# Weight sums re-dealt over two engines, and two operations on the second tile's x moved to GpSimd, in a two-stage attention and feed-forward kernel

## The chip, the cores and the metric

The kernel runs on the 8 cores of one Trainium2 chip. Each core computes 256 of the 2048 rows, in two tiles of 128 rows, and no core talks to another. A time is the device time of the slowest core in microseconds (us). The profile and the trace are of one execution; its times count from the first instruction of the core shown. TensorE multiplies matrices, VectorE, ScalarE and GpSimd work on tiles, SyncE (SP) and ScalarE issue transfers.

## The reference

Four batches of 512 rows by 512 columns. `x` is both the residual and, after a layer norm, the adjacency of a two-layer graph attention over `ctx`:

```python
x = x + attention(ctx_512, layernorm(x), W0, a_self0, a_neigh0, b0, W1, a_self1, a_neigh1, b1)
x = x + feed_forward(layernorm(x), ff_W1, ff_W2)
# attention, per graph and layer: softmax(leaky_relu(e) - 1e7 * (1 - adj)) @ feat + b, then elu
# feed_forward: bitlinear(silu(bitlinear(x, W1)), W2)
# bitlinear(x, w): x rounded to 127 steps of its row's largest |x|;
#                  w rounded to -1, 0, 1 by the mean |w| of the whole matrix
```

`ff_W1` is 512 by 2048, `ff_W2` 2048 by 512, in fp32. The mean of |w| needs the whole matrix before the first weight can be rounded.

## The kernel before

The mask term of 1e7 makes each softmax pick one neighbour, the one with the largest x. The kernel computes with that choice (`one_neighbour`), proves by bounds on norms that it was allowed (`closest`, `largest_spread`, `judge` give a `verdict`), and at the end every engine loads the verdict (L1180) and branches (L1184), to the end or to a general version that does not run here.

Per core: SP issues all loads in one queue: x in four row tiles, the context, W0, then W1 of the feed-forward (called 0 below) and W2 (called 1), each in 7 transfers of two *halves* (a half is 512 columns of the 8192 that a partition holds) and 2 of one. Six stages follow each other.

1. Choice: largest value per row (`largest`, VectorE), marks (`mark_not_top`, ScalarE), hops joined on TensorE.
2. Attention: two layers of matmuls, each with an ELU (`elu_first`, `elu_second`) whose exponent is ScalarE's. `add_attention(t)` gives x2 of tile t with its row sum.
3. Weight sums: `SUMS[i]` lists (engine, first half, count) for W1 and W2. VectorE uses `tensor_reduce`, ScalarE `Abs` with an accumulator. `weight_total(i)` adds over partitions on TensorE, and `weight_scale(i)` on VectorE gives the scale.
4. x of tile t: `centre(t)`, then in `round_x(t)` its largest |x|, step, reciprocal and the rounded `q16`; TensorE turns it (`turn_x`), ScalarE copies it (`copy_xT`). `square_x2(t)` and GpSimd's `x_rstd(t)` give 1/sigma, which enters only in the dequantisation of the silu.
5. Hidden: `round_pieces` (ScalarE), `round_piece` and `clip_block` (VectorE) make the ternary W1; `hidden(t)` is four blocks of four matmuls, `silus` on ScalarE, `hidden_max` and `scale_h` on VectorE, `round_h(t)` on GpSimd, `turn_h(t)` on TensorE, `copy_hT(t)` on ScalarE in two halves.
6. Projection: nine pieces of W2 (`PROJECT`), rounded by ScalarE or VectorE, clipped by VectorE, multiplied on TensorE into both tiles in turn; `result` adds x2, and the stores follow: tile 0 and the left half of tile 1 on SP, the right half of tile 1 on ScalarE (L951).

Between its stages TensorE runs `keep_clock(n)`, n matmuls on zeros whose result nobody reads. Their number is written out by hand. Every engine has its own hand-written order (`sync_program` to `vector_program`) and waits for semaphores in place, so an instruction behind a waiting one waits too. In ScalarE's order `warm(ACT.Silu)` loads the table for the silu; `Abs` and `Copy` are in both tables.

Of the kernel before, what the change touches and what calls it, by code (L numbers as in the profile page):

```python
# [8 lines left out]
ALU = mybir.AluOpType  # L9
# [9 lines left out]
D = H * F_OUT  # L19
FF = 2048  # L20
OWN = G * N // CORES
OT = OWN // P
# [13 lines left out]
ROUND16 = 1536.0  # L36
# [374 lines left out]
def one_neighbour(nc, A, wq, wdeq, ident, ident16, verdict, sb, pb, sem):  # L411
# [23 lines left out]
    xsum = sb("x_sum", [P, OT], FP32)  # L435
# [67 lines left out]
             ("act", 14, 1), ("dve", 15, 1)],  # L503
            [("act", 0, 2), ("dve", 2, 2), ("act", 4, 2), ("dve", 6, 2), ("act", 8, 2), ("act", 10, 2), ("act", 12, 2),
             ("act", 14, 1), ("dve", 15, 1)]]

# [8 lines left out]
    def one(name):  # L515
        return sem("s_" + name)

    def each(name, n=OT):
# [16 lines left out]
        "y_mm", "yT_cp", "h0_mm", "e0", "h0_done", "g1_mm", "e1", "x2_done", "xc_done", "xsq_done", "xstep", "xrs_set", "xdq_set"))  # L535
    xq, xT, xqT_ready, hq = (one(n) for n in ("xq", "xT", "xqT", "hq"))
    h_dequantised = one("h_dequantised")
# [22 lines left out]
    def sync_program(sp):  # L560
        def load(i, j):
            first, count = LOADS[j]
            block = A["ff1" if i == 0 else "ff2"][first * P * PC // 2:(first + count) * P * PC // 2]
            sp.dma_start(halves(raw, i, first, count), block.rearrange("(p d) -> p d", p=P)).then_inc(ff_in[i][j], 16)

        for t in range(RT):
            sp.dma_start(X[:, t, :], x_v[:, t, :]).then_inc(x_in[t], 16)  # L567
        sp.dma_start(packed[:], A["ctx"]).then_inc(packed_in, 16)
        sp.dma_start(w0[:], A["w0"]).then_inc(w0_in, 16)
        for j in range(2):  # L570
            load(0, j)
        for n in range(2):
            sp.dma_start(w1[:, 2 * n:2 * n + 2].rearrange("p c d -> p (c d)"),
                         A["w1"][n * P:(n + 1) * P, :]).then_inc(w1_in[n], 16)
        for j in range(2, len(LOADS)):
            load(0, j)
        for j in range(len(LOADS)):
            load(1, j)
        sp.wait_ge(outr[0], 1)
        sp.dma_start(out_v[:, 0, :], res[:, 0, :]).then_inc(stored[0], 16)  # L580
        sp.wait_ge(outr[1], 1)
        sp.dma_start(out_v[:, 1, 0:D // 2], res[:, 1, 0:D // 2]).then_inc(stored[1], 16)
        sp.wait_ge(verdict_ready, 1)

    def gpsimd_program(pool):
# [52 lines left out]
        def x_dequant():  # L638
# [4 lines left out]
                                    ALU.mult).then_inc(xdq_set, 1)  # L643

        def round_h(t):
            pool.wait_ge(hscale[t], 1)
            nc.gpsimd.tensor_scalar(h16[:, t, :], hid[:, t, :], ham[:, t, 2:3], ROUND16,  # L647
                                    ALU.mult, ALU.add).then_inc(hq, 1)
# [7 lines left out]
        square_ctx()  # L656
        farthest_context()
        x_rstd(0)
        row_distances()
        x_rstd(1)  # L660
# [158 lines left out]
    def scalar_program(act):  # L819
# [101 lines left out]
        square_w1(1)  # L921
        sum_pieces(0, 4)
        sum_pieces(0, 5)
        square_x2(0)
        exp_second(1)
        act.wait_ge(warmed, 1)
        warm(ACT.Silu)
        sum_pieces(0, 7)
        copy_xT(0)
        round_pieces(0, range(NP))  # L930
        silus(0, 0, 2)
        silus(0, 2, 2)
        sum_pieces(1, 0)
        copy_xT(1)
        square_x2(1)
        sum_pieces(1, 2)
        silus(1, 0, 2)
        silus(1, 2, 2)
        sum_pieces(1, 4)
        sum_pieces(1, 5)  # L940
        sum_pieces(1, 6)
        sum_pieces(1, 7)
        copy_hT(0, range(2))
# [5 lines left out]
        act.wait_ge(warmed, 2)  # L949
        act.wait_ge(outr[1], 2)  # L950
        act.dma_start(out_v[:, 1, D // 2:], res[:, 1, D // 2:]).then_inc(stored[1], 16)  # L951
        act.wait_ge(verdict_ready, 1)

    def vector_program(dve):
# [43 lines left out]
        def round_x(t):  # L998
# [5 lines left out]
            dve.wait_ge(xstep, t + 1)  # L1004
            link(nc.vector.reciprocal(xA[:, s], xan[:, s]))
            nc.vector.tensor_scalar(q16[:, t, :], xc[:, t, :], xA[:, s], ROUND16, ALU.mult, ALU.add).then_inc(xq, 1)

# [96 lines left out]
        sum_pieces(0, 1)  # L1104
        ctx_norms()
        dve.wait_ge(packed_in, 16)
        for c in range(KD):
            elu_first(c)
        sum_pieces(0, 2)
        elu_second(0)  # L1110
        add_attention(0)
        centre(0)
        round_x(0)
        sum_pieces(0, 3)
        sum_pieces(0, 6)
# [12 lines left out]
        add_attention(1)  # L1128
        centre(1)
        round_x(1)  # L1130
        hidden_max(0, 0, 0, 2)
        sum_pieces(1, 1)
        hidden_max(0, 1, 2, 2)
        scale_h(0, 2)
        sum_pieces(1, 3)
        hidden_max(1, 0, 0, 2)
        hidden_max(1, 1, 2, 2)
        scale_h(1, 2)
        sum_pieces(1, 8)
        closest()  # L1140
# [22 lines left out]
def attention_and_feed_forward(nc, A):  # L1163
    with ExitStack() as ctx:
# [12 lines left out]
        with ExitStack() as c:  # L1177
            stored = one_neighbour(nc, A, wq, wdeq, ident, ident16, verdict, *scope(c))

            proved = nc.values_load(verdict[0:1, 0:1], min_val=0, max_val=1)  # L1180
            nc.sync.wait_ge(stored[0], 16)
            nc.scalar.wait_ge(stored[1], 32)
        for engine in engines:
# [65 lines left out]
```

## Time and profile before

| | |
|---|---|
| time, 3 runs | median 65.05 us, 65.0 to 67.89 |
| profiled execution | 64.64 us |
| its slowest core, first to last instruction | 62.7 us (core 5) |
| spans of the 8 cores | 61.9 to 62.7 us |
| TensorE matmuls | 49.5 us, 79% of the span, with the fills |
| VectorE | 45.1 us, 72% |
| ScalarE | 42.9 us, 68% |
| GpSimd | 20.3 us, 32% |
| DMA | 11.63 MB, mean 185 GB/s |

The profile's page gives busy times, the span in 40 slices, the chain of waits that ended last, and groups of instructions by line. The loads keep the DMA engines full for about the first 37 us; behind that only the result is stored. A line as L751 is that of the kernel's listing; names such as `w_sums<-ff_raw` are the tile written and the tile read.

### The profile page before, as it was taken

The page shows a single profiled execution, that of the slowest core. Times are in us where ns is not written, and L with a number is a line of the kernel's source. Part 1 is how long each engine was busy: PE and PEld are TensorE (multiplying, and loading weights), DVE is VectorE, ACT ScalarE, POOL GpSimd, SP SyncE. Part 2 cuts the span into 40 slices and gives each one's busy share as a digit, 9 for nine tenths or more (in the row PEclk, how much of TensorE's full clock was granted, in tenths as well). Part 3 has the DMA queues.
Part 4 walks back from the last instruction along what each step waited for, and adds up shares of the span by engine and source line. Part 5 has one row for each costly group of instructions (what it writes and reads, how often), then busy time and mean ns, then how long its engine had stood idle before and what let it go on. Part 6 is the DMA issues. An engine that isn't in the chain of part 4 may idle for free.

```text
span 62.7 us, 816 instructions; the slowest of 8 cores (61.9 to 62.7 us)
## 1 busy us (share of the span) xinstructions
PE 49.2 (79%) x231; PEld 22.5 (36%) x231; DVE 45.3 (72%) x97; ACT 42.9 (69%) x75; POOL 20.6 (33%) x38
## 2 busy tenths in 40 slices
PE   0697997969599999939188947999999989997000
PEld 0232634936253343423023422434746434241000
DVE  3246643379996699988999999999956788957300
ACT  1808149769980999995997399769999999900000
POOL 4300006000500000979899600674197404200000
PEclk9999999999999999999999999999999999999955
DMA  0594999999999999999999960000000000000540
GB/s 0 176 306 129 292 241 310 335 324 298 340 322 371 371 312 311 323 353 329 340 361 344 316 239 13 0 0 0 0 0 0 0 0 10 0 0 16 185 144 10
DMA packets 4185, 11.63 MB, mean 186 GB/s; under 512 B 465, under 2 KB 721, under 8 KB 4178
## 3 DMA queue, kind: packets, MB, share of 16 engines
q1 hardware_dynamic: 4032, 11.42, 56.9%
q10 hardware_dynamic: 146, 0.13, 0.7%
q8 instruction: 3, 0.05, 0.3%
q14 instruction: 4, 0.03, 0.3%
HBM read 11.02 MB, written 0.52 MB: 184 GB/s over the span
## 4 chain that ended last, share of the span: by engine, by line
PE 33%; ACT 22%; DMA 16%; issue 8%; DVE 8%; SPq 5%; DVEq 1%; ACTq 0%
DMA ff_raw<-in_ff 16%; PE bank_pair L751 12%; PE bank L712 12%; ACT w2q L855 7%; PE bank L771 4%; ACT hidden L893 4%; ACT hqT L899 3%; PE bank_pair L672 3%; SPq L567 3%; ACT w2q L862 3%; DVE w2q L1024 2%; ACT L821 2%; PE bank L706 2%; DVE w_sums L974 1%; ACT elu_exp_second L875 1%
## 5 line engine op out<-in xcount | busy, mean ns | idle before, releaser
L974 DVE TENSOR_REDUCE w_sums<-ff_raw 128x1 f32<-128x1024 f32 (+1 forms) x9 | 9.7, 1093 | 1.5 <-DMA ff_raw<-in_ff 1.4
L672 PE MATMUL bank<-clock_fill 128*128 128x512 bf16 x40 | 10.1, 379 | 0.0
L751 PE MATMUL bank_pair<-w1q,xqT 128*128 128x512 bf16 x32 | 7.6, 379 | 2.1 <-issue 1.8
L771 PE MATMUL bank<-w2q,hqT 128*128 128x512 bf16 x32 | 7.8, 380 | 0.5 <-DVE w2q L1041 0.3
L712 PE MATMUL bank<-w,hT 128*128 128x512 f32 x16 | 7.4, 604 | 0.6 <-DVE hT L981 0.6
L672 PE MATMUL bank_pair<-clock_fill 128*128 128x512 bf16 x19 | 6.1, 475 | 2.1 <-DVE clock_fill L1094 2.1
L893 ACT ACTIVATE hidden<-bank_pair,x_dequant 128x1024 f32<-128x1024 f32 x4 | 4.5, 1115 | 2.5 <-PE bank_pair L751 2.1
L855 ACT ACTIVATE w2q<-ff_raw 128x1024 bf16<-128x1024 f32 (+1 forms) x6 | 5.8, 974 | 0.0
L825 ACT ACTIVATE not_largest<-x_rows,top 128x512 f16<-128x512 f32 x4 | 2.9, 721 | 4.2 <-DVE top L959 4.2
L751 PEld LDWEIGHTS bank_pair<-w1q,xqT 128*128 128x128 bf16 x32 | 2.8, 97 | 6.9 <-issue 3.2
L672 PEld LDWEIGHTS bank<-clock_fill 128*128 128x128 bf16 x40 | 3.7, 100 | 4.3 <-issue 1.3
L1046 DVE TENSOR_REDUCE h_block_max<-hidden 128x1 f32<-128x1024 f32 x4 | 4.9, 1214 | 0.1
L647 POOL TENSOR_SCALAR h_rounded<-hidden,h_absmax 128x2048 f16<-128x2048 f32 x2 | 3.9, 1970 | 2.9 <-DVE h_absmax L1053 2.9
L959 DVE MAX8 top<-x_rows 128x8 f32<-128x512 f32 x4 | 2.8, 692 | 2.8 <-DMA x_rows<-in_x 2.8
L862 ACT ACTIVATE w1q<-ff_raw,w_scale 128x1024 int16<-128x1024 f32 x4 | 4.3, 1136 | 0.7 <-DVE w_scale L1019 0.7
L771 PEld LDWEIGHTS bank<-w2q,hqT 128*128 128x128 bf16 x32 | 2.9, 97 | 5.1 <-DVE w2q L1041 2.1
L712 PEld LDWEIGHTS bank<-w,hT 128*128 128x128 f32 x16 | 2.9, 189 | 4.7 <-issue 3.6
L862 ACT ACTIVATE w2q<-ff_raw,w_scale 128x1024 int16<-128x1024 f32 x4 | 4.5, 1153 | 0.0
L603 POOL TENSOR_SCALAR far<-far 128x1 f32<-128x1 f32 x1 | 4.4, 4431 | 0.1
L635 POOL TENSOR_SCALAR x_var_eps<-x_centred_sumsq 128x1 f32<-128x1 f32 x2 | 0.4, 190 | 11.8 <-ACT squares L881 11.8
L1041 DVE TENSOR_SCALAR w2q<-w2q 128x1024 bf16<-128x1024 int16 (+1 forms) x9 | 3.4, 400 | 0.8 <-ACT w2q L862 0.7
L899 ACT ACTIVATE hqT<-bank_pair 128x1024 bf16<-128x1024 f16 x4 | 4.0, 1016 | 0.0
(107 smaller groups left out, 85.5 us busy)
## 6 DMA issues: line engine op xcount, KB each, us to landing
ff_raw<-in_ff SPq DMA_DIRECT2D x14, 512.0 KB, 16.0
x_rows<-in_x SPq DMA_DIRECT2D x4, 256.0 KB, 3.9
w<-in_w SPq DMA_DIRECT2D x2, 512.0 KB, 11.2
ff_raw<-in_ff SPq DMA_DIRECT2D x4, 256.0 KB, 16.2
ctx_b_a<-in_ctx SPq DMA_DIRECT2D x1, 266.0 KB, 6.9
w<-in_w SPq DMA_DIRECT2D x1, 256.0 KB, 7.1
out<-result SPq DMA_DIRECT2D x1, 256.0 KB, 2.7
out<-result SPq DMA_DIRECT2D x1, 128.0 KB, 2.4
```

What stands on the lines that cost most here:

```text
L603: link(nc.gpsimd.tensor_scalar(far[:, 0, 0:1], far[:, 1, 0:1], far[:, 1, 1:2], far[:, 1, 2:3], ALU.min, ALU.min))
L647: nc.gpsimd.tensor_scalar(h16[:, t, :], hid[:, t, :], ham[:, t, 2:3], ROUND16, ALU.mult, ALU.add).then_inc(hq, 1)
L672: nc.tensor.matmul(unused[:, 0:D], fill[:, 0:P], fill[:], start=True, stop=True)
L712: last = nc.tensor.matmul(ps_g[t][:], hT[:, c, t * P:(t + 1) * P], w1[:, c, :], start=False, stop=(c == KD - 1))
L751: last = nc.tensor.matmul(ps_1[f], xqT[:, t, kc, :], w1q[:, f, kc, :], start=(kc == 0), stop=(kc == KD - 1))
L771: last = nc.tensor.matmul(ps_out[t][:], hqT[:, t, kc, :], w2q[:, kc, :], start=(n == 0), stop=(kc == sum(PROJECT[-1]) - 1))
L855: nc.scalar.activation(halves(wq, i, first, count), halves(raw, i, first, count), ACT.Abs, accum_out=wsums[:, i, n:n + 1]).then_inc(summed ...
L862: nc.scalar.activation(piece(wint, i, j), piece(raw, i, j), ACT.Copy, scale=wscale[:, i:i + 1]).then_inc(rounded[i]["act"], 2)
L893: nc.scalar.activation(hid[:, t, first * D:(first + count) * D], pair[first // 2][:, at:at + count * D], ACT.Silu, scale=xdq[:, t:t + 1]). ...
L899: nc.scalar.activation(hqT[:, t, h:h + HK].rearrange("p c n -> p (c n)"), ps_h[t][:, h * P:(h + HK) * P], ACT.Copy, bias=-ROUND16).then_in ...
L974: nc.vector.tensor_reduce(wsums[:, i, n:n + 1], halves(raw, i, first, count), AX.X, ALU.add, apply_absolute_value=True).then_inc(summed[i] ...
L1046: link.add(nc.vector.tensor_reduce(hmx[:, t, n:n + 1], hid[:, t, first * D:(first + count) * D], AX.X, ALU.max, apply_absolute_value=True))
```

## The change

The order of ScalarE and VectorE is rewritten in several places, two operations move to GpSimd, and one store moves to SP.

- W2's sums: nine pieces become six. ScalarE has halves 0, 1, then 4, 5, then 8 to 13 in one instruction; VectorE has 2, 3, then 6, 7, then 14, 15.
- Tile 1 of x: GpSimd centres it and rounds it. VectorE keeps the largest |x|, step and reciprocal, which now signals `xfactor`, and does `hidden_max(0, 0, 0, 2)` ahead of them.
- ScalarE: `square_x2(0)` ahead of the sum (0, 5); the sum (0, 7) and `copy_xT(0)` ahead of the table load; W2's first sum between the two silus of tile 0; the last silu of tile 1 in two instructions.
- VectorE: `ctx_norms` behind `elu_first`; the sum (0, 3) ahead of `elu_second(0)`; the last `hidden_max` of tile 1 in two.
- GpSimd: `row_distances` ahead of `x_rstd(0)`, then `centre` and `round_x`.
- The right half of tile 1 is stored by SP, and SP instead of ScalarE waits for the landing of tile 1.

```diff
-            [("act", 0, 2), ("dve", 2, 2), ("act", 4, 2), ("dve", 6, 2), ("act", 8, 2), ("act", 10, 2), ("act", 12, 2),
-             ("act", 14, 1), ("dve", 15, 1)]]
+            [("act", 0, 2), ("dve", 2, 2), ("act", 4, 2), ("dve", 6, 2), ("act", 8, 6), ("dve", 14, 2)]]
@@ sync_program
-        sp.wait_ge(outr[1], 1)
-        sp.dma_start(out_v[:, 1, 0:D // 2], res[:, 1, 0:D // 2]).then_inc(stored[1], 16)
+        for n in range(2):
+            part = slice(n * D // 2, (n + 1) * D // 2)
+            sp.wait_ge(outr[1], n + 1)
+            sp.dma_start(out_v[:, 1, part], res[:, 1, part]).then_inc(stored[1], 16)
@@ gpsimd_program
+        def centre():
+            pool.wait_ge(x2_done, OT)
+            nc.gpsimd.tensor_scalar(xc[:, 1, :], X2[:, 1, :], float(D), xsum[:, 1:2], ALU.mult,
+                                    ALU.subtract).then_inc(xc_done, 1)
+
+        def round_x():
+            pool.wait_ge(xfactor, 1)
+            nc.gpsimd.tensor_scalar(q16[:, 1, :], xc[:, 1, :], xA[:, 1:2], ROUND16, ALU.mult, ALU.add).then_inc(xq, 1)
...
         farthest_context()
+        row_distances()
         x_rstd(0)
-        row_distances()
+        centre()
+        round_x()
         x_rstd(1)
@@ scalar_program
         sum_pieces(0, 4)
+        square_x2(0)
         sum_pieces(0, 5)
-        square_x2(0)
         exp_second(1)
+        sum_pieces(0, 7)
+        copy_xT(0)
         act.wait_ge(warmed, 1)
         warm(ACT.Silu)
-        sum_pieces(0, 7)
-        copy_xT(0)
         round_pieces(0, range(NP))
         silus(0, 0, 2)
+        sum_pieces(1, 0)
         silus(0, 2, 2)
-        sum_pieces(1, 0)
         copy_xT(1)
         square_x2(1)
         sum_pieces(1, 2)
         silus(1, 0, 2)
-        silus(1, 2, 2)
+        silus(1, 2, 1)
+        silus(1, 3, 1)
         sum_pieces(1, 4)
-        sum_pieces(1, 5)
-        sum_pieces(1, 6)
-        sum_pieces(1, 7)
         copy_hT(0, range(2))
...
-        act.wait_ge(outr[1], 2)
-        act.dma_start(out_v[:, 1, D // 2:], res[:, 1, D // 2:]).then_inc(stored[1], 16)
@@ vector_program
-            link(nc.vector.reciprocal(xA[:, s], xan[:, s]))
-            nc.vector.tensor_scalar(q16[:, t, :], xc[:, t, :], xA[:, s], ROUND16, ALU.mult, ALU.add).then_inc(xq, 1)
+            if t:
+                nc.vector.reciprocal(xA[:, s], xan[:, s]).then_inc(xfactor, 1)
+            else:
+                link(nc.vector.reciprocal(xA[:, s], xan[:, s]))
+                nc.vector.tensor_scalar(q16[:, t, :], xc[:, t, :], xA[:, s], ROUND16, ALU.mult, ALU.add).then_inc(xq, 1)
...
-        ctx_norms()
         dve.wait_ge(packed_in, 16)
         for c in range(KD):
             elu_first(c)
+        ctx_norms()
         sum_pieces(0, 2)
+        sum_pieces(0, 3)
         elu_second(0)
         add_attention(0)
         centre(0)
         round_x(0)
-        sum_pieces(0, 3)
         sum_pieces(0, 6)
...
         add_attention(1)
-        centre(1)
+        hidden_max(0, 0, 0, 2)
         round_x(1)
-        hidden_max(0, 0, 0, 2)
         sum_pieces(1, 1)
         hidden_max(0, 1, 2, 2)
         scale_h(0, 2)
+        sum_pieces(1, 5)
+        hidden_max(1, 0, 0, 2)
+        hidden_max(1, 1, 2, 1)
+        hidden_max(1, 2, 3, 1)
+        scale_h(1, 3)
         sum_pieces(1, 3)
-        hidden_max(1, 0, 0, 2)
-        hidden_max(1, 1, 2, 2)
-        scale_h(1, 2)
-        sum_pieces(1, 8)
         closest()
...
-            nc.scalar.wait_ge(stored[1], 32)
+            nc.sync.wait_ge(stored[1], 32)
```

## Rows read from the trace of the kernel before

**Rows 1.** The cores: span in us and mean granted TensorE clock

```profile
core 5: 62.7 us, clock 0.988
```

**Rows 2.** Chain of waits, merged: start us, us, what

```profile
26.24 1.28 ACT L821
...
43.95 3.72 ACT w2q L855 x8
...
50.42 1.02 ACT hqT L899
...
55.41 2.78 PE bank L771 x12
```

**Rows 3.** Timeline of ScalarE: start, us, what, [idle before <-releaser]

```profile
27.64 0.61 ACT L855 ACTIVATE w1q<-ff_raw 128x512 bf16<-128x512 f32 x1
...
38.45 0.58 ACT L885 ACTIVATE xqT<-bank 128x512 bf16<-128x512 f16 x1
...
47.58 1.92 ACT L899 ACTIVATE hqT<-bank_pair 128x1024 bf16<-128x1024 f16 x2
```

**Rows 4.** Timeline of VectorE

```profile
14.75 0.68 DVE L1066 TENSOR_REDUCE ctx_sumsq<-ctx_squares 128x4 f32<-128x512 f32 x1
...
18.71 1.21 DVE L974 TENSOR_REDUCE w_sums<-ff_raw 128x1 f32<-128x1024 f32 x1
21.21 0.69 DVE L986 SCALAR_TENSOR_TENSOR gat_out<-elu_exp_second,bank 128x512 f32<-128x512 f32 x1 [1.29 <-ACT elu_exp_second L875]
...
24.70 2.93 DVE L974 TENSOR_REDUCE w_sums<-ff_raw 128x1 f32<-128x1024 f32 x3
...
28.90 0.17 DVE L1015 TENSOR_REDUCE w_sum<-bank 128x1 f32<-128x9 f32 x1 [0.68 <-PE bank L732]
...
35.42 0.08 DVE L990 DVE_READ_ACCUMULATOR x_after_attention<-gat_out,x_rows 128x1 f32 x1
...
37.16 0.49 DVE L1006 TENSOR_SCALAR x_rounded<-x_centred,x_factor 128x512 f16<-128x512 f32 x1
```

**Rows 5.** Timeline of TensorE's matmuls

```profile
37.71 0.40 PE L739 MATMUL bank<-ident,x_rounded 128*128 128x128 f16 x4 [0.78 <-DVE x_rounded L1006]
...
39.09 3.63 PE L751 MATMUL bank_pair<-w1q,xqT 128*128 128x512 bf16 x16 [0.33 <-ACT xqT L885]
...
47.76 0.35 PE L732 MATMUL bank<-w_sums,ones 128*128 128x9 f32 x2
```

**Rows 6.** Timeline of GpSimd

```profile
9.65 1.04 POOL L609 TENSOR_TENSOR ctx_squares<-ctx_b_a 128x512 f32<-128x512 f32 x1 [7.44 <-DMA ctx_b_a<-in_ctx]
...
31.15 4.43 POOL L603 TENSOR_SCALAR far<-far 128x1 f32<-128x1 f32 x1
...
41.71 1.97 POOL L647 TENSOR_SCALAR h_rounded<-hidden,h_absmax 128x2048 f16<-128x2048 f32 x1 [0.69 <-DVE h_absmax L1053]
```

**Rows 7.** DMA issues: KB each, median us from issue to landing

```profile
out<-result SPq DMA_DIRECT2D x1, 128.0 KB, 2.0
out<-result ACTq DMA_DIRECT2D x1, 128.0 KB, 3.5
```

**Rows 8.** Line 1184, the branches: ns min/median/max, start us

```profile
L1184 DVEq COMPARE_BRANCH  x1: 94/94/94, 58.9 to 58.9; - x1
L1184 SPq COMPARE_BRANCH  x1: 59/59/59, 60.5 to 60.5; - x1
L1184 ACTq COMPARE_BRANCH  x1: 68/68/68, 62.7 to 62.7; - x1
```

**Rows 9.** Windows: us, busy by engine, granted clock, DMA share, GB/s

```profile
61.50:62.00 0.50, 0.00 (x0) 0.00 (x0) 0.00 (x0) 0.00 (x0) 0.00 (x0) 0.50 0.05 10
63.50:64.00 0.50, 0.00 (x0) 0.00 (x0) 0.00 (x0) 0.00 (x0) 0.00 (x0) 0.50 0.05 16
```

**Rows 10.** The page's DMA queues: packets, MB, share of 16 engines

```profile
q14 instruction: 4, 0.03, 0.3%
```

**Rows 11.** The page's 40 slices: granted TensorE clock in tenths

```profile
PEclk9999999999999999999999999999999999999995
```

More of the change, by code:

```diff
@@ L535, in one_neighbour @@
         "y_mm", "yT_cp", "h0_mm", "e0", "h0_done", "g1_mm", "e1", "x2_done", "xc_done", "xsq_done", "xstep", "xrs_set", "xdq_set"))
-    xq, xT, xqT_ready, hq = (one(n) for n in ("xq", "xT", "xqT", "hq"))
+    xq, xfactor, xT, xqT_ready, hq = (one(n) for n in ("xq", "xfactor", "xT", "xqT", "hq"))
     h_dequantised = one("h_dequantised")
```

## The prediction

> **What bounds the kernel now.** I read four views in this order. First the spans of the cores: the profiled execution took 64.64 us, its slowest core spans 62.7 us with a mean granted TensorE clock of 0.988 [rows 1], so 1.9 us lie around the span. Then the chain of waits: it runs through ScalarE's table load and the last W1 sum, through TensorE's hidden blocks, through 3.72 us of W2 sums on ScalarE (four pairs of an instruction and its accumulator read), ScalarE's copies of h and at last 12 matmuls [rows 2]. No engine is the bound throughout; the limit changes from stage to stage. So the third view is the timeline of each engine [rows 3 to 6], and the fourth is the end, where transfers and branches are alone [rows 7 to 10].
>
> The reader is to see four hand-overs. (1) W1's scale: VectorE begins it at 28.90 [rows 4], because the last ScalarE sum ran from 27.64 behind the table load of 26.24 [rows 2, 3]. (2) The second tile's x: rounded on VectorE at 37.16 to 37.65 [rows 4], turned by TensorE, and copied by ScalarE at 38.45, which is 0.34 later than TensorE was ready (37.71 + 0.40), since a W2 sum stood in front; TensorE starts the second tile's 16 matmuls at 39.09 [rows 3, 5]. (3) From there to W2's total at 47.76 TensorE works without a gap: 8.67 us of matmuls, transposes and fills [rows 5]. (4) ScalarE copies the second tile's first half of h at 50.42 [rows 2], though TensorE had turned it by 49.9: ScalarE was late with its sums, then two copies from 47.58 and one rounding. From 50.42 to TensorE's end at 58.19 (55.41 + 2.78) are 7.77 us.
>
> **W1's scale.** The change puts the table load and its 0.20 us activation behind the last sum and the copy of the first x. That sum then ends 1.4 us earlier (28.35 becomes 26.9), and as the square of x now stands ahead of a sum that had waited for its load, about 0.3 more: 26.6. VectorE becomes the last one. It does the context norms (0.6 net [rows 4]) behind the first ELU and the sum of halves 6 and 7 (1.12 net, of the 1.21 in [rows 4]) ahead of the second ELU instead of behind it. From 18.71: 0.6 + 1.12 + 1.12 gives 21.55 for elu_second, 0.34 later than the 21.21 of before. Its three sums behind round_x (24.70 to 27.63) become two. They start at 25.04, the last waits a little for its load, and they end at about 27.2. The ELU of tile 1, 0.68, follows at once (its exp is ready), so the scale begins at 27.83 instead of 28.90: **1.07 us earlier**. ScalarE must meanwhile have done copy (27.1), table load (28.4) and activation; it rounds from 28.5 instead of 29.55, so both engines shift alike. GpSimd has the row distances now ahead of the first 1/sigma, about 5.7 us without the stall below, from 20.25: done near 26, and the dequantisation wants it near 29.8. Hidden; if the 4.43 us instruction [rows 6] stalled here too, it would be done at 30.8, about 1.0 us late, and eat this term.
>
> **x of tile 1.** Roundings, clips and add_attention run as before, 1.07 earlier: x2 is complete at 34.43 instead of 35.50 [rows 4]. GpSimd centres it (L995's work) while VectorE takes the largest h (1.13 net; its silu is over at 34.3). An elementwise [128x512] with scalars is not in GpSimd's rows. Nearest are the rounding of h, 2048 elements in 1.97, a quarter of which is 0.49, and the product of two 512-element tiles, 1.04 [rows 6]; below nothing is excluded. I take 0.6, nearer the first, which is the same operation, with some fixed cost; the range is 0.5 to 1.04. Centring is then over at 35.15 and even at 1.04 (35.6) only meets VectorE, who is free at 35.56. VectorE's reduction, step and reciprocal take 1.07, the factor is there at 36.65, and GpSimd rounds from 36.75 to 37.35. So of the 1.07 only 0.3 is left at this point (before: 37.65), because the largest h now stands in the path and a hand-over was added. TensorE turns x to 37.80, ScalarE is free (its sum and silu are over at 36.45), copies at 37.85 rather than 38.45, and the matmuls start at 38.49: **0.60 earlier**. At 1.04 for the rounding it is 0.16 earlier. By the Trainium skill (GPSIMD Engine Reference, § Elementwise — side-by-side cycle accounting) VectorE is the engine for elementwise work and a tight loop of 512 elements takes 769 ns on GpSimd; by that the matmuls would start 0.43 earlier instead of 0.60.
>
> GpSimd's 4.43 us [rows 6] is an instruction on one column beside VectorE's roundings and clips. The first tile's rounding of h (41.71 to 43.68) lay beside reductions of VectorE all the way and took 1.97 [rows 6]. What VectorE does beside both moved operations is a reduction, so I add no stall.
>
> **Behind it.** TensorE's gapless 8.67 us put W2's total at 47.16. The sums must be ready: ScalarE now has one sum of 3072 elements instead of four instructions. A sum of 512 takes 0.61 [rows 3], one of 1024 a third of 3.72 less that, 1.04 [rows 2]; by the same slope 3072 take about 2.8 against 3.72, and it starts behind the last silu at 42.7, done 45.6; VectorE, with its extra hidden_max and the sum of halves 14 and 15 in an idle place, is done at about 45.8. Both are ahead of TensorE, so the total is bound by TensorE's fills and is earlier by 0.60 only. ScalarE's two copies (45.6 to 47.4) are over before the scale at 48.10; its rounding runs 48.15 to 49.3, TensorE has turned the second tile at 49.29, and the copy that was at 50.42 is at 49.33. This is 0.60 + 0.49 (ScalarE's lateness removed) = **1.09 earlier**, and the remaining 7.77 us are the same work in the same order, with VectorE waiting for ScalarE's roundings as before. TensorE ends at 57.1.
>
> **The end.** The last half of the result goes out on SP behind the other half instead of on ScalarE. The issue can begin when both the result (58.0) and SP's earlier issue (57.65 + 0.57) are over: 58.2, 0.1 later than ScalarE would. Landing took 3.5 on ScalarE's queue and 2.0 on SP's [rows 7]. These are the two ends for the landing: nothing gained, or 1.4. I think it stays near 3.5. In 61.5 to 62.0, long after the bulk, another 5 KB move [rows 9]: a last few packets come late. The instruction queue on the same engines has 8 KB packets [rows 10], and VectorE branches at 58.9 [rows 8], just ahead; I read the late packets as ones behind its instruction load, and VectorE branches as before. I take 0.2 for the whole. By the Trainium skill (DMA: Bandwidth & Descriptors, § Issuing engines are not separate DMA queues) the issuing engine saves only issue time; by that the end gains nothing and loses the 0.1.
>
> A second part lies outside the span. The engine that waits for the last landing is now SP. Before, ScalarE branched at 62.7 [rows 8], and 1.1 us later, after the span, 8 KB moved (16 GB/s in 0.5 us [rows 9]): its instructions behind the branch. SP branched at 60.5 [rows 8], and up to 62.5 nothing moved but the late packets. If what SP needs is at hand, the kernel ends about 1.1 + 0.4 us sooner after the last landing. Ends: 0 and 1.5; I take **1.1**, since the 1.9 us around the span must hold that load if the time counts to the last engine.
>
> **Sum.** 1.09 + 0.2 + 1.1 = 2.4 off 64.64 is 62.2. The median of the runs is 65.05, 0.4 above the profiled execution, so I forecast **62.6 us**, a ratio of 0.962. What a measurement can tell from no change is 2%, that is 63.75 to 66.35.
>
> **Rivals.**
> - *The end gives nothing outside* (chance 0.25). For it: no row shows how the 1.9 us are counted. The time is then 65.05 - 1.3 = 63.8, on the border of 2%.
> - *The new landing is as quick as SP's* (0.14). For it: the 2.0 row; against it: the late packets. The gain in the span is 1.4 instead of 0.2, and the time 61.4 to 62.6.
> - *GpSimd's hand-over eats the gain of the body* (0.14): centring and rounding at 1.04 each, or a stalled row distance, leave 0.2 to 0.65 of the 1.09. Time 63.1 to 64.8 by what the end gives.
> - *Slower: TensorE's clock* (0.04). Between the fills, which end at 35.87 (37.71 - 0.78 - 1.06), and the turning of x at 37.41 TensorE stands idle 1.5 us; before it was 0.78 there [rows 5]. If the clock falls to its half level, the 16 matmuls (3.63 [rows 5]) take 3.6 us more and all of it is on the path: 66.2 or more. Against it: the gap from the fills' end at 27.1 to L732 at 28.4 left the granted clock at its upper level, which it leaves only in the last slice [rows 11], more than 2 us behind the last matmul. It decides if 1.5 us of idle time already bring it down.
>
> **How the numbers follow.** The forecast has 0.43. 61.5 takes in the quick landing with part of the outside gain, 64.0 the case without the outside gain and a worn body; outside lie the slower side, half of the GpSimd case and the very best: 0.2. Faster by over 2%: the forecast, the quick landing, half of the first rival and a part of the third, 0.70. Within 2%: 0.25. Slower: 0.05.
>
> **What would show each step.** VectorE's w_sum L1015 at 27.8, not 28.9; x_centred and x_rounded of tile 1 as GpSimd rows near 0.6; the second tile's L751 at 38.5; L732 of W2 at 47.2, bound by fills; hqT at 49.3; L771 ending at 57.1; three issues on SP with the last landing; SP branching last and the time less than 1.9 above the span. I am wrong if GpSimd's instructions take over 1 us, if the clock falls, or if the time stays 1.9 above the span.

## The result, and the profile after

| us | kernel before | changed kernel |
|---|---|---|
| median (lowest to highest) | 66.34 (65.0 to 67.89), 4 runs | 66.85 (66.39 to 67.35), 4 runs |
| profiled execution | 64.64 | 66.39 |
| its slowest span, and what lies around it | 62.7, 1.9 | 64.6, 1.8 |

The ratio of the changed kernel to the one before is **1.027, interval 1.017 to 1.037**: slower, and whether by more than 2% stays open, where 62.6 us and a ratio of 0.962 had been forecast. (The median of before holds two slow runs above 67 us; all ratios here and below compare fast runs only, the medians hold all.)

First the spans of the cores, as in [rows 1], in us with the mean granted TensorE clock:

```profile
core 0: 62.2 us, clock 0.989
core 1: 64.0 us, clock 0.961
core 2: 63.5 us, clock 0.964
core 3: 61.9 us, clock 0.987
core 4: 64.5 us, clock 0.967
core 5: 64.5 us, clock 0.960
core 6: 62.4 us, clock 0.988
core 7: 64.6 us, clock 0.966
```

Two groups stand side by side on both dies: three cores at 0.987 to 0.989 with 61.9 to 62.4 us, five at 0.960 to 0.967 with 63.5 to 64.6 us. Next the page's granted clock in 40 slices of 1.6 us, core 7, to set beside [rows 11]:

```profile
PEclk9999999999999999999999998569999999999997
```

The clock falls between 38.8 and 43.6 us. Two windows of half a us on core 7, laid out as in [rows 9], show by how much: the granted clock is 1.00, then 0.50, which is the lower of TensorE's two levels, 1.2 instead of 2.4 GHz.

```profile
39.00:39.50 0.50, 0.23 (x4) 0.23 (x5) 0.50 (x2) 0.00 (x0) 0.21 (x1) 1.00 0.01 4
40.00:40.50 0.50, 0.50 (x2) 0.10 (x1) 0.50 (x1) 0.50 (x2) 0.00 (x0) 0.50 0.00 0
```

What stood ahead of it is in the timelines of core 7, first TensorE's matmuls (as [rows 5]), then those of core 3, which kept its clock:

```profile
35.78 0.81 PE L684 MATMUL bank<-clock_fill 128*128 128x512 bf16 x3
39.27 0.40 PE L751 MATMUL bank<-ident,x_rounded 128*128 128x128 f16 x4 [2.68 <-POOL x_rounded L653]
...
40.53 4.93 PE L763 MATMUL bank_pair<-w1q,xqT 128*128 128x512 bf16 x16
...
50.50 0.28 PE L744 MATMUL bank<-w_sums,ones 128*128 128x6 f32 x2
...
52.48 7.88 PE L783 MATMUL bank<-w2q,hqT 128*128 128x512 bf16 x32
```

```profile
37.98 0.40 PE L751 MATMUL bank<-ident,x_rounded 128*128 128x128 f16 x4 [2.69 <-POOL x_rounded L653]
39.07 3.63 PE L763 MATMUL bank_pair<-w1q,xqT 128*128 128x512 bf16 x16
47.75 0.28 PE L744 MATMUL bank<-w_sums,ones 128*128 128x6 f32 x2
49.73 7.88 PE L783 MATMUL bank<-w2q,hqT 128*128 128x512 bf16 x32
```

TensorE now stands idle 2.7 us for the second tile's x on every core, where it had been 0.78. The 16 matmuls of that tile take 3.63 us on cores 0, 3 and 6, and 4.43 to 5.31 on the five others. On some of the five the transposes and the three fills ahead of them are slow too, so the whole cost shows from the turning of x to the end of the 16 matmuls: 4.72 us on the three cores, 6.11 to 6.39 on the five, 1.4 to 1.7 more. The reason for the idle time is on GpSimd (as [rows 6]), and VectorE waits for it too (as [rows 4]), both on core 7:

```profile
35.28 2.04 POOL L648 TENSOR_SCALAR x_centred<-x_after_attention,x_sum 128x512 f32<-128x512 f32 x1 [10.04 <-DVE x_after_attention L998]
38.52 0.69 POOL L653 TENSOR_SCALAR x_rounded<-x_centred,x_factor 128x512 f16<-128x512 f32 x1 [1.21 <-DVE x_factor L1014]
```

```profile
27.26 0.69 DVE L982 TENSOR_REDUCE w_sums<-ff_raw 128x1 f32<-128x512 f32 x1 [0.69 <-DMA ff_raw<-in_ff]
...
28.57 0.17 DVE L1026 TENSOR_REDUCE w_sum<-bank 128x1 f32<-128x9 f32 x1
...
35.09 1.22 DVE L1057 TENSOR_REDUCE h_block_max<-hidden 128x1 f32<-128x1024 f32 x1
37.35 0.69 DVE L1009 TENSOR_REDUCE x_absmax<-x_centred 128x1 f32<-128x512 f32 x1 [1.04 <-POOL x_centred L648]
```

The rounding took the 0.6 that was expected, 0.69. The centring, same tile, same engine, took 2.04. VectorE's largest h, the row of 35.09, was over a us before it. The chain of waits of core 7 shows that the centring is on the path; none of these four stood in the chain of before, which went through a silu, a W2 sum and the copy of x here:

```profile
35.28 2.05 POOL x_centred L648
37.35 0.70 DVE x_absmax L1009
38.52 0.70 POOL x_rounded L653
39.27 0.40 PE bank L751 x4
```

The VectorE rows also show W1's scale: it begins at 28.57, right behind a sum that waited 0.69 us for its load.

ScalarE's sum of 3072 elements, which stands for the four pairs of [rows 2]:

```profile
46.14 2.75 ACT L867 ACTIVATE w2q<-ff_raw 128x3072 bf16<-128x3072 f32 x1
```

The end of core 7: the issues of the result (KB each, median us to landing, as [rows 7]), the branches (as [rows 8]) and a window behind the last branch (as [rows 9]):

```profile
out<-result SPq DMA_DIRECT2D x2, 128.0 KB, 2.6
```

```profile
L1195 ACTq COMPARE_BRANCH  x1: 68/68/68, 59.0 to 59.0; - x1
...
L1195 DVEq COMPARE_BRANCH  x1: 94/94/94, 61.1 to 61.1; - x1
L1195 SPq COMPARE_BRANCH  x1: 59/59/59, 64.5 to 64.5; - x1
```

```profile
65.50:66.00 0.50, 0.00 (x0) 0.00 (x0) 0.00 (x0) 0.00 (x0) 0.00 (x0) 0.50 0.04 16
```

SP is now the last to branch, and again 8 KB move 1.0 us later (16 GB/s in 0.5 us), as they did 0.8 us behind ScalarE's branch in [rows 8, 9]. What lies around the span was 1.75 to 1.85 us in the four runs, against 1.94 in the profiled execution of before.

### The profile page after: what moved, and what is told of

It is laid out like the page before. It is cut to its first block, busy times and chain, and to the rows that moved or that the text cites. A ratio compares the mean times of both kernels' runs of the same rounds, so it can differ in the third digit from the quotient of the medians.

```text
span 64.5 us, 816 instructions; the slowest of 8 cores (61.9 to 64.6 us)
## 1 busy us (share of the span) xinstructions
PE 50.7 (79%) x231; PEld 23.0 (36%) x231; DVE 44.7 (69%) x96; ACT 42.4 (66%) x70; POOL 18.0 (28%) x40
## 4 chain that ended last, share of the span: by engine, by line
DMA 26%; PE 22%; DVE 15%; SPq 13%; issue 8%; POOL 4%; ACT 4%; DVEq 1%; ACTq 0%
DMA ff_raw<-in_ff 26%; PE bank_pair L763 8%; PE bank L684 7%; SPq L563 7%; PE bank L783 4%; ACT w2q L874 4%; DVE w1q L1045 3%; POOL x_centred L648 3%; SPq L566 3%; DVE w2q L1035 2%; SPq L572 2%; DVE w1q L1035 2%; PE bank_pair L771 1%; POOL x_rounded L653 1%; DVE x_absmax L1009 1%
## 5 line engine op out<-in xcount | busy, mean ns | idle before, releaser
L982 DVE TENSOR_REDUCE w_sums<-ff_raw 128x1 f32<-128x1024 f32 (+1 forms) x9 | 10.4, 1153 | 1.6 <-DMA ff_raw<-in_ff 1.5
L763 PE MATMUL bank_pair<-w1q,xqT 128*128 128x512 bf16 x32 | 9.2, 442 | 1.9 <-issue 1.8
L1057 DVE TENSOR_REDUCE h_block_max<-hidden 128x1 f32<-128x1024 f32 (+1 forms) x5 | 4.8, 1000 | 2.6 <-ACT hidden L905 2.6
L905 ACT ACTIVATE hidden<-bank_pair,x_dequant 128x1024 f32<-128x1024 f32 (+1 forms) x5 | 4.7, 944 | 2.5 <-PE bank_pair L763 2.5
L867 ACT ACTIVATE w2q<-ff_raw 128x1024 bf16<-128x1024 f32 (+1 forms) x3 | 4.8, 1616 | 0.0
L648 POOL TENSOR_SCALAR x_centred<-x_after_attention,x_sum 128x512 f32<-128x512 f32 x1 | 2.0, 2036 | 9.1 <-DVE x_after_attention L998 9.1
L684 PEld LDWEIGHTS bank_pair<-clock_fill 128*128 128x128 bf16 x19 | 2.1, 120 | 4.5 <-DVE clock_fill L1105 2.1
```

Of the source, the lines that this page charges most:

```text
L648: nc.gpsimd.tensor_scalar(xc[:, 1, :], X2[:, 1, :], float(D), xsum[:, 1:2], ALU.mult, ALU.subtract).then_inc(xc_done, 1)
L684: nc.tensor.matmul(unused[:, 0:D], fill[:, 0:P], fill[:], start=True, stop=True)
L763: last = nc.tensor.matmul(ps_1[f], xqT[:, t, kc, :], w1q[:, f, kc, :], start=(kc == 0), stop=(kc == KD - 1))
L867: nc.scalar.activation(halves(wq, i, first, count), halves(raw, i, first, count), ACT.Abs, accum_out=wsums[:, i, n:n + 1]).then_inc(summed ...
L905: nc.scalar.activation(hid[:, t, first * D:(first + count) * D], pair[first // 2][:, at:at + count * D], ACT.Silu, scale=xdq[:, t:t + 1]). ...
L982: nc.vector.tensor_reduce(wsums[:, i, n:n + 1], halves(raw, i, first, count), AX.X, ALU.add, apply_absolute_value=True).then_inc(summed[i] ...
```

## The experiments

The theory after the two traces: GpSimd's centring is slow (that the subtraction is what makes it so is the question of e4, e7 and e8); x then comes 1.1 us later than forecast; the idle TensorE loses its clock on most cores; the rest of the change does what it should. The rivals: the hand-over to GpSimd costs by itself, at any price of its operations; VectorE's reduction beside it slows the centring; the moved store or the new order of sums is to blame; the clock follows the lateness but costs little.

### The x part undone: e2_x_back

Centring and rounding of tile 1 both back on VectorE, in the order of before; sums, silus and the store as changed.

```diff
@@ gpsimd_program
-        centre()
-        round_x()
...
@@ vector_program
+        centre(1)
+        round_x(1)
         hidden_max(0, 0, 0, 2)
-        round_x(1)
```

> The changed kernel with both operations on x of tile 1 back on VectorE, in the order of before; all else of the change stays. Theory A: TensorE's idle time ahead of the turning of x is 0.8 us as before, the hidden matmuls take 3.63 us on all cores, the W1 scale's gain (0.2 to 1.2 us by core) and 0.5 us of ScalarE's lateness come through: 1 to 1.5 us faster than before, about 64.0, and 2.5 us or more faster than the changed kernel. Rival B: no faster than 66.4. Rival C (the loss is in the end, the third store on SP): as slow as the changed kernel too.

Measured: median 63.14 us (62.79 to 63.38, 4 runs) against 65.25 for the kernel before on the same chip, ratio 0.967 [0.957, 0.977]. TensorE's matmuls on core 2:

```profile
36.51 0.40 PE L749 MATMUL bank<-ident,x_rounded 128*128 128x128 f16 x4 [0.78 <-DVE x_rounded L1012]
37.60 3.63 PE L761 MATMUL bank_pair<-w1q,xqT 128*128 128x512 bf16 x16
```

VectorE's two instructions there:

```profile
34.34 0.49 DVE L1001 TENSOR_SCALAR x_centred<-x_after_attention,x_sum 128x512 f32<-128x512 f32 x1
...
35.97 0.48 DVE L1012 TENSOR_SCALAR x_rounded<-x_centred,x_factor 128x512 f16<-128x512 f32 x1
```

The idle time is 0.78 as in [rows 5], the 16 matmuls take 3.63 on every core, and the change without its x part is some 3% faster. So the sums, the silus and the store hold nothing that makes it slow.

### The x part alone: e3_x_only

The kernel before with GpSimd's `centre` and `round_x`, `xfactor`, `row_distances()` ahead of `x_rstd(0)`, and `hidden_max(0, 0, 0, 2)` ahead of `round_x(1)`, and nothing else.

```diff
@@ gpsimd_program, kernel before
-        x_rstd(0)
         row_distances()
+        x_rstd(0)
+        centre()
+        round_x()
...
@@ vector_program
-        centre(1)
+        hidden_max(0, 0, 0, 2)
         round_x(1)
-        hidden_max(0, 0, 0, 2)
```

> The kernel before with only the x part of the change: GpSimd centres and rounds x of tile 1 behind the row distances, with the largest h ahead. Theory A: x of tile 1 is 2.0 us later than before, TensorE idles 2.7 us, its clock falls on some cores, and the time is 2 to 4 us above before, more than the changed kernel's, as no sum is gained. Rival B: within 1 us of before.

Measured: 67.47 us (67.09 to 67.81, 4 runs), ratio 1.032 [1.018, 1.046]. GpSimd and TensorE on core 1:

```profile
35.33 2.04 POOL L647 TENSOR_SCALAR x_centred<-x_after_attention,x_sum 128x512 f32<-128x512 f32 x1 [9.03 <-DVE x_after_attention L1001]
```

```profile
39.33 0.40 PE L750 MATMUL bank<-ident,x_rounded 128*128 128x128 f16 x4 [2.68 <-POOL x_rounded L652]
```

The centring takes 2.04, TensorE is idle 2.68 on every core, and the 16 matmuls take 4.35 to 5.31 on six of the eight. The x part is slower by itself, by about as much as the rest gains. The two ratios, 1.032 times 0.967, give 0.998 while the whole change stands at 1.027, a gap of 1.9 us. Some 0.3 of it is a cover: in the kernel before ScalarE copied x 0.34 late [rows 3, 5], and a later x hides behind that (from its turning to its matmuls 1.38 us before, 1.09 here). Another 0.3 is the loads: W1's scale began at 27.57 in the mean of the cores in e2_x_back's profiled execution and at 27.91 in the changed kernel's, with the same code ahead of it. The rest isn't settled; the intervals are wide enough for much of it.

### Half of the x part: e1_centre_back

Only the centring back on VectorE, ahead of the largest h; the rounding stays on GpSimd.

```diff
@@ gpsimd_program
-        centre()
         round_x()
@@ vector_program
+        centre(1)
         hidden_max(0, 0, 0, 2)
         round_x(1)
```

> The changed kernel with the centring of tile 1 back on VectorE (ahead of the first largest h); the rounding stays on GpSimd. Theory A (GpSimd's centring of 2.04 us, against 0.49 on VectorE, makes x of tile 1 late, and TensorE's idle time of 2.7 us then brings its clock to half level on five of eight cores): x is rounded about 0.6 us earlier than in the changed kernel, because the largest h of 1.13 us still stands in the path; TensorE idles about 2.0 us instead of 2.7; the second tile's hidden matmuls take 3.6 us on more cores than three; time 64.5 to 66. Rival B (the re-dealt W2 sums or the new orders of ScalarE and VectorE are what costs): stays at 66.4 to 67.

Measured: 65.75 us (65.27 to 66.59, 4 runs) against 65.25, with no ratio that could tell it from no change. TensorE is idle 2.05 to 2.06 on all cores, and on three of the eight its clock falls:

```profile
37.86 0.40 PE L750 MATMUL bank<-ident,x_rounded 128*128 128x128 f16 x4 [2.06 <-POOL x_rounded L653]
39.06 4.99 PE L762 MATMUL bank_pair<-w1q,xqT 128*128 128x512 bf16 x16
```

That is core 1; cores 4 and 5 take 5.10 and 4.96, the others 3.63. Neither half of the x part is free: with only the rounding away, the largest h in the path and the hand-over still make x late.

### The clock alone: e5_fills

The changed kernel with 15 instead of 3 fills ahead of the turning of the second x, so that TensorE works while it waits. x comes no earlier.

```diff
-        keep_clock(3, single[1])
+        keep_clock(15, single[1])
         turn_x(1)
```

> The changed kernel with 15 instead of 3 fills ahead of the turning of x of tile 1 (12 more at 0.216 us are 2.6 us, just the idle time). It takes away the clock's part alone. Theory A: the granted clock stays at its upper level in the second tile, the hidden matmuls take 3.63 us on all cores instead of 4.4 to 5.3 on five, and the slowest core is 1 to 1.7 us earlier than in the changed kernel, about 65.4; what is left is the pure lateness of x. If the clock did not matter: unchanged, 66.8.

Measured: 65.02 us (64.38 to 69.06, 12 runs), ratio 0.996 [0.990, 1.001]. Two rows of core 0:

```profile
35.43 3.40 PE L684 MATMUL bank<-clock_fill 128*128 128x512 bf16 x15
...
40.01 3.63 PE L763 MATMUL bank_pair<-w1q,xqT 128*128 128x512 bf16 x16
```

The centring still takes 2.04, but the 16 matmuls take 3.63 on all eight cores. From the median of 66.85 to that of 65.02 are **1.8 us for the clock** (the two ratios, 1.027 and 0.996, would give 2.0; the traces had 1.4 to 1.7 on the cores that fell): it alone makes the difference between slower and no change. The late x keeps the rest, 65.02 against the 63.14 of e2_x_back on the same chip. x is turned 1.9 us later there than in e2_x_back, counted from the start of the fills ahead of it.

### What makes the centring slow: e4_centre_add, e7_pointer_first, e8_max_behind

The first two leave the centring of tile 1 out, so they tell what an instruction costs and are no kernels to use. In e4_centre_add `subtract` becomes `add`, all else of the instruction the same:

```diff
-            nc.gpsimd.tensor_scalar(xc[:, 1, :], X2[:, 1, :], float(D), xsum[:, 1:2], ALU.mult,
-                                    ALU.subtract).then_inc(xc_done, 1)
+            nc.gpsimd.tensor_scalar(xc[:, 1, :], X2[:, 1, :], float(D), xsum[:, 1:2], ALU.mult,
+                                    ALU.add).then_inc(xc_done, 1)
```

> The changed kernel with the row sum added instead of subtracted in GpSimd's centring, so x of tile 1 is not centred; the instruction has the same operands and the same neighbours. Theory S (the subtraction as the second operation is what GpSimd does slowly): 0.6 to 0.8 us instead of 2.04, as the rounding, which multiplies and adds, took 0.69. Theory O (the order of constant and column, or the fp32 output, or what runs beside it): still 2.0.

In e7_pointer_first the row's sum is the first operand and the constant is added:

```diff
+            nc.gpsimd.tensor_scalar(xc[:, 1, :], X2[:, 1, :], xsum[:, 1:2], float(D), ALU.mult,
+                                    ALU.add).then_inc(xc_done, 1)
```

> The changed kernel with GpSimd's centring written like its rounding: times the column, plus the constant, but with its fp32 output; x of tile 1 is not centred. Theory S and the theory that the order of the operands decides both say 0.6 to 0.8 us; if it is the fp32 output or what runs beside it, it stays at 2.0.

In e8_max_behind the subtraction stays, and VectorE has nothing to do while GpSimd centres:

```diff
         add_attention(1)
-        hidden_max(0, 0, 0, 2)
         round_x(1)
+        hidden_max(0, 0, 0, 2)
```

> The changed kernel with the first largest h of tile 0 behind round_x of tile 1 on VectorE, so VectorE stands still while GpSimd centres. Theory S or O (the instruction itself is slow): centring stays 2.04 us, and x is rounded no earlier than in the changed kernel, as the centring already ended 1.04 us behind the largest h; time within 0.5 us of the changed kernel. If VectorE's reduction beside it had slowed it: 0.6 to 0.8 us, x of tile 1 rounded at least 1.3 us earlier.

Measured, GpSimd on core 0 of the three in that order:

```profile
34.33 0.70 POOL L648 TENSOR_SCALAR x_centred<-x_after_attention,x_sum 128x512 f32<-128x512 f32 x1 [9.04 <-DVE x_after_attention L998]
```

```profile
34.25 0.69 POOL L648 TENSOR_SCALAR x_centred<-x_after_attention,x_sum 128x512 f32<-128x512 f32 x1 [8.08 <-DVE x_after_attention L998]
```

```profile
35.28 2.04 POOL L648 TENSOR_SCALAR x_centred<-x_after_attention,x_sum 128x512 f32<-128x512 f32 x1 [9.41 <-DVE x_after_attention L998]
```

VectorE on core 0 of e8_max_behind, idle 2.18 us until the centring is done:

```profile
37.35 0.69 DVE L1009 TENSOR_REDUCE x_absmax<-x_centred 128x1 f32<-128x512 f32 x1 [2.18 <-POOL x_centred L648]
```

The addition takes 0.70 with the same tiles, types and neighbours; which operand comes first makes no difference to it; and with VectorE idle the subtraction takes 2.04 all the same. **The subtraction is what makes the centring slow, not the hand-over and not VectorE beside it.** With the addition TensorE was idle 1.54 us (e7_pointer_first: 1.53), and every core kept its clock: 3.63 for the 16 matmuls everywhere, one run each at 64.85 and 64.35 us. The 0.76 us of idle time above the 0.78 of before are what the largest h in the path and the hand-over cost. e8_max_behind was as slow as the change, 66.49 us (65.85 to 66.97, 4 runs), ratio 1.022 [1.014, 1.031], with 2.7 us idle and five cores at 4.16 to 5.23.

### The same result without a subtraction: e10_negated_sum

GpSimd negates the 128 row sums first, then adds.

```diff
+            link(nc.gpsimd.tensor_scalar(xneg[:], xsum[:, 1:2], -1.0, None, ALU.mult))
-            nc.gpsimd.tensor_scalar(xc[:, 1, :], X2[:, 1, :], float(D), xsum[:, 1:2], ALU.mult,
-                                    ALU.subtract).then_inc(xc_done, 1)
+            nc.gpsimd.tensor_scalar(xc[:, 1, :], X2[:, 1, :], float(D), xneg[:], ALU.mult,
+                                    ALU.add).then_inc(xc_done, 1)
```

> The changed kernel with its centring written as an addition of the negated row sum, which GpSimd forms first on one column (0.2 us). Theory S: 0.2 + 0.70 us and two hand-overs are over within VectorE's largest h of 1.13, so TensorE idles 1.54 us as in e4, the clock stays at its upper level on all cores, x of tile 1 is 1.1 us earlier than in the changed kernel, and the time is 2 to 2.5 us lower: 64.0 to 64.6, 1 us above e2, where the largest h is not in the path and nothing is handed over.

Measured: 64.27 us (63.49 to 65.5, 7 runs) against 64.80, ratio 0.985 [0.979, 0.992]. GpSimd and then TensorE on core 3:

```profile
34.23 0.24 POOL L649 TENSOR_SCALAR x_minus_sum<-x_sum 128x1 f32<-128x1 f32 x1 [9.47 <-DVE x_after_attention L1000]
34.58 0.70 POOL L650 TENSOR_SCALAR x_centred<-x_after_attention,x_minus_sum 128x512 f32<-128x512 f32 x1
36.49 0.69 POOL L655 TENSOR_SCALAR x_rounded<-x_centred,x_factor 128x512 f16<-128x512 f32 x1 [1.22 <-DVE x_factor L1016]
```

```profile
37.23 0.40 PE L753 MATMUL bank<-ident,x_rounded 128*128 128x128 f16 x4 [1.67 <-POOL x_rounded L655]
38.32 3.63 PE L765 MATMUL bank_pair<-w1q,xqT 128*128 128x512 bf16 x16
```

This kernel computes the same centred x as the changed one, and the addition takes 0.70 here too, so it was not the other values in e4 and e7 that made it quick. One instruction of 0.24 us more turns the slower kernel into one slightly faster than before. It is still about 1.1 us behind e2_x_back (64.27 against 63.14; on different chips whose kernels before stood at 64.80 and 65.25), and the trace gives most of that: TensorE waits 1.67 to 1.73 instead of 0.78 us for x.

### The store alone: e6_store_only

The kernel before, with the right half of tile 1 stored by SP and SP waiting for the landing.

```diff
@@ sync_program, kernel before
-        sp.wait_ge(outr[1], 1)
-        sp.dma_start(out_v[:, 1, 0:D // 2], res[:, 1, 0:D // 2]).then_inc(stored[1], 16)
+        for n in range(2):
+            part = slice(n * D // 2, (n + 1) * D // 2)
+            sp.wait_ge(outr[1], n + 1)
+            sp.dma_start(out_v[:, 1, part], res[:, 1, part]).then_inc(stored[1], 16)
```

> The kernel before with only the store part of the change: the last half of the result is issued by SP behind the other half, and SP waits for both. By the spans of before and of the changed kernel, TensorE's last matmul to the end of the span went from 4.6 us (mean of the cores) to 4.3: 0.3 us faster, ratio 0.995. If the landing were as quick as 2.0 us behind the issue: 1.2 faster. If the time around the span hung on the engine that waits: another 1.1 faster; the changed kernel already speaks against it with 1.8 us around its span. If the third store costs: slower than before.

Measured: 64.93 us (64.16 to 68.74, 12 runs) against 64.91, ratio 0.998 [0.992, 1.003]. SP's timeline on core 0:

```profile
57.45 0.35 SPq L580 DMA_DIRECT2D out<-result  x1
58.05 1.74 SPq L584 DMA_DIRECT2D out<-result  x2
```

The store part gives nothing that can be measured in the time. By the Trainium skill (DMA: Bandwidth & Descriptors, § Issuing engines are not separate DMA queues) another issuing engine saves only issue time; the ratio of 0.998 agrees, and both issues on one engine take 1.74 us here. One small gain lies outside the span: with SP waiting last it is 1.78 us in the mean of all such kernels (1.68 to 1.88), with ScalarE last 1.97 (1.83 to 2.05), and in this experiment alone 1.84 against 1.96. So the part outside the span gives 0.1 to 0.2 us where 1.1 was forecast.

### The rest of the forecast: e9_fewer_fills

e2_x_back with 6 instead of 10 fills ahead of W2's total, since the sums should be ready before it.

```diff
-        keep_clock(10, single[0])
+        keep_clock(6, single[0])
```

> The kernel with both operations on x back on VectorE (e2), and 6 instead of 10 fills ahead of W2's total. In e2 the total is bound by TensorE's fills at 46.27 on the core shown, while the last sum was ready at 45.6 and VectorE is busy with the verdict's rows until 46.2. Four fills less are 0.86 us: the scale comes about 0.4 us earlier (VectorE bounds it then), the turning of h of tile 1 0.8 us earlier, and the copy behind it 0.4 to 0.5: about 62.7, ratio 0.96, if the fills were pure delay. If the clock needs them: hidden or projection matmuls slower, and no gain over e2's 63.1.

Measured: 63.02 us (62.41 to 65.8, 6 runs), ratio 0.971 [0.964, 0.978], not to be told from e2_x_back. Within the trace, from the start of the second tile's 16 matmuls to TensorE's end are 18.02 us on core 1, against 18.52 in e2_x_back and 19.09 before. So the fills did bound W2's total, as the prediction had it, but half a us less in the body is too little to show between these intervals.

## Why the prediction was wrong

Its steps in its own order; where it worked on core 5, so do I.

- **W1's scale 1.07 earlier: right in kind, too large.** It began at 28.19 on core 5, 0.71 earlier than 28.90 and 0.36 later than forecast. Over the eight cores the gain runs from 1.2 to a loss of 0.3 (core 7, 28.28 to 28.57), with a mean of 0.46, since VectorE now waits for loads. On core 5 it does so where the change put a W1 sum ahead of the second ELU. That sum waited 0.62 us, and `elu_second` began at 21.92 where I had 21.55, which is the 0.36:

```profile
20.78 1.22 DVE L982 TENSOR_REDUCE w_sums<-ff_raw 128x1 f32<-128x1024 f32 x1 [0.62 <-DMA ff_raw<-in_ff]
```

  On five other cores the last sum waits too, 0.22 to 0.69, as the row of 27.26 shows. I had no wait in the first place and "a little" in the second. GpSimd's row distances did stay hidden: the 4.43 us instruction of [rows 6] took 0.39 to 0.61 in its new place.
- **x of tile 1, GpSimd's centring at 0.6: the step that failed.** It took 2.04, beyond both bounds, 0.5 and 1.04. Of the 1.44 too little, 0.4 was covered, since VectorE was to be free only 0.41 behind the centring; 1.03 remained and the rounding added 0.09: 1.12 together. TensorE's idle time shows it, 2.68 instead of 1.5. On core 5 the turning of x began at 38.90 instead of 37.41: 0.36 from W1 and 1.13 from here. My nearest rows were a rounding (multiply, add) and a product. I wrote "the same operation", and for the rounding it was (0.69). The centring ends in a subtraction, and no row of a wide tile had one on GpSimd. "Below nothing is excluded" left the low side open; the high side was closed at 1.04 without a reason. The figure I set beside it from the Trainium skill (GPSIMD Engine Reference, § Elementwise — side-by-side cycle accounting), 769 ns for 512 elements, is near the 0.69 and 0.70 of the multiply-add forms and far from the 2.04, where the measurement decides.
- **The slower rival, TensorE's clock, had 0.04, and it is what happened.** Its mechanism was right: idle time at that place, a fall of the clock to the lower of its two levels, 1.2 instead of 2.4 GHz, and the cost in the 16 matmuls and what stands just ahead of them. Its condition was not met at the forecast price: at 1.53 to 1.73 us idle no core of three kernels fell. At the real price it was. I had priced each rival with the others at their likeliest values; the GpSimd rival and the clock rival were one chain, and together they needed a chance of their own. Its size was too large, since the clock comes back within the matmuls: from the turning of x to TensorE's end core 5 took 21.02 us (38.90 to 59.92) against the 19.69 forecast, 1.3 more and not 3.6.
- **ScalarE's lateness, 0.49: right.** From the start of the second tile's matmuls to TensorE's end were 19.09 us before and 18.53 with x in place, 0.56 less. The sum of 3072 took 2.75 for an estimate of 2.8.
- **The landing, 0.2 in the span: not shown.** From TensorE's end to the span's end a core took 4.63 us before and 4.29 after, in the mean of eight, 0.3 less. But the same store gave 4.55 in e2_x_back and 4.48 in e6_store_only, and within one run the cores differ by 1 us.
- **1.1 us outside the span: wrong.** The time stayed 1.8 above the span with SP branching last, 0.1 to 0.2 less than before, and the store alone gave 0.998. The 8 KB follow whichever engine branches last; that SP would find its instructions at hand was an assumption that [rows 8, 9] allowed but did not show. This was the first rival, at 0.25.

The account closes on core 5. To a forecast of 62.25 for such an execution come 0.36 for W1, 1.13 for x, 1.33 for the clock, 0.94 outside the span (1.79 us where 0.85 had been forecast) and 0.28 for the end (4.58 us where 4.3 had been): 66.29. Core 7 is 0.1 longer: 66.39, as measured.

That e2_x_back, at 63.14 us and 0.967 [0.957, 0.977], lies near the forecast of 62.6 and 0.962 is luck. Without the x part the prediction's own terms would have come to about 1.07 for W1, 0.3 for ScalarE's copy of x, 0.49, 0.2 and 1.1, some 3.2 us; the kernel gained 2.1.

What is not settled: why a subtraction is slow on GpSimd (a subtraction with both operands swapped, or as a single operation, was not tried), and why at the same idle time some cores keep their clock and others lose it. In the changed kernel the granted clock falls between 0.1 us ahead of the turning of x (core 1) and 1.4 us behind it (core 4), with 2.67 to 2.69 us of idle time on every core.

The best version is e2_x_back, with e9_fewer_fills beside it: both about 3% below the kernel before.

## What to carry to other kernels

Price an instruction on another engine by a row with the same arithmetic operations, not only the same shape and form; where none is there, leave the high bound well open, or write the operation in a form that has a row (here a negated sum and an addition). Where a late operand leaves TensorE idle, work out the idle time at the high bound of every price ahead of it, not at the likeliest, and put fills there if it is longer than an idle time that left the clock alone (here 1.73 us did, and 2.05 did not on three cores). And before moving work off the busier engine, follow the whole chain through the hand-over: here VectorE did the two operations in 0.49 and 0.48 us, without a hand-over between them and its largest value.

## What the runs showed of the hardware

- GpSimd, 128 by 512 elements of fp32 with two scalars: multiply and add 0.69 to 0.70 us, multiply and subtract 2.04, on every core of every run that has them. With the addition the order of the operands made no difference, and with the subtraction a busy or idle VectorE made none. VectorE's reduction of 128 by 1024 took 1.22 beside it, as it did in the kernel before without it.
- TensorE's granted clock after idle time at one and the same place: kept on all cores after 0.78 and after 1.53 to 1.73 us, lost on three of eight after 2.05, on five, six and five of eight after 2.68. A core that lost it took 1.1 to 1.7 us longer from there to the end of the 16 matmuls. Twelve more matmuls on zeros in that gap kept it everywhere.
- A GpSimd instruction on one column took 4.43 us beside VectorE's roundings and clips [rows 6] on six of the eight cores, 1.30 on the two where it began earliest, and 0.39 to 0.61 on all cores of the changed kernel, where it ran ahead of them.
- 8 KB move about 1 us behind the last engine's branch, be it ScalarE or SP. The time is 1.83 to 2.05 us above the span with ScalarE last and 1.68 to 1.88 with SP last.
